# x for the residual sum loaded into image chunks already convolved, with another bank order and a halved last group

**Trace summary.** The page is one execution under the profiler, slowest core; times in us unless marked ns, Lnnn a source line. Parts: engine busy times, 40 slices in busy tenths (PEclk is TensorE's granted clock), DMA queues, the critical chain, the costliest instruction groups (busy, mean ns, idle before and its releaser), DMA issues.

```text
span 336.5 us, 5542 instructions; the slowest of 8 cores (333.5 to 336.5 us)
## 1 busy us (share of the span) xinstructions
PE 263.9 (78%) x2338; PEld 134.1 (40%) x2338; DVE 214.9 (64%) x302; ACT 184.7 (55%) x200; POOL 3.2 (1%) x7
## 2 busy tenths in 40 slices
PE   0020000799999999999999999999999999999840
PEld 0000000753444555444445555444445544444440
DVE  0767787936566666666666666666666666665541
ACT  1020000178786677777767666777767777777400
POOL 0010000200000000000000000000000000000000
PEclk9999999979999999999999999999999999999995
DMA  7999999300000254555555444444454545444466
GB/s 212 307 332 317 334 339 308 128 0 2 0 2 30 88 138 129 137 135 137 134 134 133 126 126 127 125 127 126 140 149 146 138 135 145 139 134 129 130 196 242
DMA packets 12744, 50.95 MB, mean 151 GB/s; under 512 B 2000, under 2 KB 2352, under 8 KB 10800
## 3 DMA queue, kind: packets, MB, share of 16 engines
q1 hardware_dynamic: 11664, 50.34, 51.1%
q10 hardware_dynamic: 1056, 0.27, 0.4%
HBM read 33.82 MB, written 16.78 MB: 150 GB/s over the span
## 4 chain that ended last, share of the span: by engine, by line
PE 74%; DMA 20%; DVE 2%; issue 1%; SPq 0%; POOLq 0%; DVEq 0%; POOL 0%; ACT 0%
PE yps L351 35%; PE hps L340 31%; DMA image<-x 16%; PE zps L372 8%; DMA sums<-xo 2%; DMA out<-sums 2%; DVE sums L305 1%; DVE stats L312 1%; DVE mv L268 1%; SPq L167 0%; POOLq L76 0%; POOL rstd L204 0%; ACT ysb L223 0%; DVEq L267 0%; DVE dist L261 0%
## 5 line engine op out<-in xcount | busy, mean ns | idle before, releaser
L214 ACT ACTIVATE hid<-hps,b 128x1024 f32<-128x1024 f32 x128 | 135.8, 1111 | 43.4 <-PE hps L340 43.4
L351 PE MATMUL yps<-hid,w 128*64 128x512 f32 x512 | 123.8, 605 | 0.0
L298 DVE STREAM_TRANSPOSE image<-ysb 128x512 f32<-128x512 f32 x64 | 68.1, 1065 | 85.6 <-ACT ysb L223 85.6
L223 ACT ACTIVATE ysb<-yps,b 128x512 f32<-128x512 f32 x64 | 44.1, 689 | 29.1 <-PE yps L351 29.1
L340 PE MATMUL hps<-xhi,w1hi 64*128 64x512 f32 x256 | 57.7, 446 | 2.2 <-POOL w1lo L207 2.2
L351 PEld LDWEIGHTS yps<-hid,w 128*64 128x64 f32 x512 | 31.1, 136 | 60.0 <-issue 60.0
L312 DVE BATCH_NORM_STATS2 stats<-image 128x6 f32<-128x512 f32 x64 | 39.6, 681 | 19.3 <-DMA image<-x 19.3
L340 PE MATMUL hps<-xhi,w1lo 64*128 64x512 f32 x256 | 51.4, 395 | 0.0
L340 PE MATMUL hps<-xlo,w1hi 64*128 64x512 f32 x256 | 51.2, 394 | 0.0
L292 DVE SCALAR_TENSOR_TENSOR xlo<-image,nmean,xhi 128x512 fp32r<-128x512 f32 x64 | 48.1, 752 | 2.3
L340 PEld LDWEIGHTS hps<-xhi,w1hi 64*128 64x128 f32 x256 | 24.4, 185 | 38.9 <-DVE xlo L292 27.6
(11 more groups left out here) (31 smaller groups left out, 19.6 us busy)
## 6 DMA issues: line engine op xcount, KB each, us to landing
sums<-xo SPq DMA_DIRECT2D x32, 512.0 KB, 6.4
out<-sums SPq DMA_DIRECT2D x32, 512.0 KB, 4.5
image<-x SPq DMA_DIRECT2D x15, 1024.0 KB, 13.4
image<-x SPq DMA_DIRECT2D x2, 512.0 KB, 11.3
w<-w1t ACTq DMA_DIRECT2D x1, 128.0 KB, 17.4
w<-w2t ACTq DMA_DIRECT2D x1, 64.0 KB, 20.5
alpha<-alphas ACTq DMA_DIRECT2D x1, 48.0 KB, 12.5
cw<-cwt ACTq DMA_DIRECT2D x1, 12.0 KB, 5.7
```

The lines of the kernel that those rows point to most:

```text
L214: nc.scalar.activation(hid[:, c % 2, k], hps[:, k], ACT.Gelu, bias=b1[:, k:k + 1]).then_inc(gelu_done, 1)
L223: nc.scalar.activation(ysb[:, c % 2], yps[:, c % 2], ACT.Identity, bias=b2[:, 0:1]).then_inc(ycopied, 1)
L298: V.transpose(turned(c), ysb[:, c % 2]).then_inc(transposed, 1)
L351: last = T.matmul(yps[i * C:(i + 1) * C, c % 2], w2[:, k], hid[:, c % 2, k, i], start=k == 0, stop=k == KH - 1)
```

**Timings so far.**

- time, median of 3 runs: 338.87 us (338.14 to 339.78)
- the profiled execution, its own time: 338.3 us
- its span, slowest core: 336.5 us
- spans of the 8 cores: 333.5 to 336.5 us
- busy: PE, DVE, ACT: 263.9, 214.9, 184.7 us
- load of x for a group, 512 KB, issue to landing: 6.4 us (median of 32)
- store of a group, 512 KB, issue to landing: 4.5 us (median of 32)
- highest rate of a fortieth of the span, in the loading of the image: 339 GB/s

**Computes.**

```
def _gn(v, G=32, eps=1e-5):            # group norm without scale, 2 channels a group
    ...
h = einsum('bchw,oc->bohw', _gn(x), w1) + b1      # 64 -> 256 channels
h = gelu(h)
y = einsum('bchw,oc->bohw', h, w2) + b2           # 256 -> 64 channels
# y in 4 x 4 patches: rfft2, times a complex weight of each channel, irfft2
y = irfft2(rfft2(patches(y)) * w)                 # a circular convolution in the patch
out = x + y                                       # x: 8 x 64 x 256 x 256, f32
```

**Change tried.** Groups of the first two batches still use `sums`. From the third batch on, x for group g of batch b is loaded into two chunks of `image` that belong to batch b - 2, and the sum is made and stored from there; the four loads of a batch are issued together after the last sum of batch b - 2. The groups of the last batch use the banks of `hps`, `hps`, `yps`, `zps` in this order (before: `zps`, `hps`, `hps`, `yps`), and the first of them no longer waits for the sum before it. The last group is added and stored in two halves.

```diff
-SUMS = 4
+SUMS = 2 * GROUPS
+LAST = BATCHES * GROUPS - 1
-        sums = sb("sums", [P, SUMS, NI, CW])
+        sums = sb("sums", [P, GROUPS, NI, CW])
         def z_of(n):
-            return (zps[:], hps[:, 0], hps[:, 1], yps[:])[max(n - FIRST_LAST, 0) % (BANKS // NI)]
+            return (hps[:, 0], hps[:, 1], yps[:], zps[:])[n - FIRST_LAST] if n >= FIRST_LAST else zps[:]
+        def sum_of(n):
+            b, g = divmod(n, GROUPS)
+            first = (b - 2) * BATCH + g * EVERY
+            return image[:, first:first + EVERY] if b >= 2 else sums[:, g]
             def load_sums(n):
-                sp.dma_start(sums[:, n % SUMS], xo[:, n]).then_inc(xo_in[n % SUMS], 16)
+                sp.dma_start(sum_of(n), xo[:, n]).then_inc(xo_in[n % SUMS], 16)
...
-            for n in range(SUMS):
+            for n in range(GROUPS):
                 load_sums(n)
-            for n in range(groups):
+            for n in range(LAST):
                 sp.wait_ge(z_added, n + 1)
-                sp.dma_start(out[:, n], sums[:, n % SUMS]).then_inc(x_out[n % SUMS], 16)
-                before = n - 1
-                if 0 <= before < groups - SUMS:
-                    sp.wait_ge(x_out[before % SUMS], 16 * (before // SUMS + 1))
-                    load_sums(before + SUMS)
+                sp.dma_start(out[:, n], sum_of(n)).then_inc(x_out[n % SUMS], 16)
+                if 1 <= n <= GROUPS:
+                    sp.wait_ge(x_out[n - 1], 16)
+                    load_sums(n - 1 + GROUPS)
+                if n % GROUPS == GROUPS - 1:
+                    for m in range(n + GROUPS + 1, min(n + 2 * GROUPS, LAST) + 1):
+                        load_sums(m)
+            for i in range(NI):
+                sp.wait_ge(z_added, LAST + 1 + i)
+                sp.dma_start(out[:, LAST, i], sum_of(LAST)[:, i]).then_inc(x_out[LAST % SUMS], 16)
...
             def add_x(n):
...
-                part = sums[:, n % SUMS]
-                V.tensor_tensor(part, z_of(n), part, ALU.add).then_inc(z_added, 1)
+                part = sum_of(n)
+                if n < LAST:
+                    V.tensor_tensor(part, z_of(n), part, ALU.add).then_inc(z_added, 1)
+                else:
+                    for i in range(NI):
+                        V.tensor_tensor(part[:, i], z_of(n)[:, i], part[:, i], ALU.add).then_inc(z_added, 1)
...
             def convolve(n):
...
-                if 1 <= n <= FIRST_LAST:
+                if 1 <= n < FIRST_LAST:
                     pe.wait_ge(z_added, n)
-                elif n >= FIRST_LAST + BANKS // NI:
-                    pe.wait_ge(z_added, n - BANKS // NI + 1)
+                if n == LAST:
+                    pe.wait_ge(z_added, FIRST_LAST)
```

More of the change, by code:

```diff
@@ L32 @@
 EVERY = BATCH // GROUPS
-SUMS = 4
+SUMS = 2 * GROUPS
 FIRST_LAST = (BATCHES - 1) * GROUPS
-BANKS = 8
+LAST = BATCHES * GROUPS - 1
 STAT = 6
@@ L177, in _ @@
                 load(piece)
-            for n in range(SUMS):
+            for n in range(GROUPS):
                 load_sums(n)
-            groups = BATCHES * GROUPS
-            for n in range(groups):
+            for n in range(LAST):
                 sp.wait_ge(z_added, n + 1)
-                sp.dma_start(out[:, n], sums[:, n % SUMS]).then_inc(x_out[n % SUMS], 16)
-                before = n - 1
-                if 0 <= before < groups - SUMS:
-                    sp.wait_ge(x_out[before % SUMS], 16 * (before // SUMS + 1))
-                    load_sums(before + SUMS)
+                sp.dma_start(out[:, n], sum_of(n)).then_inc(x_out[n % SUMS], 16)
[8 more added lines that the diff above has]
+                sp.dma_start(out[:, LAST, i], sum_of(LAST)[:, i]).then_inc(x_out[LAST % SUMS], 16)
             for k in range(SUMS):
-                sp.wait_ge(x_out[k], 16 * (groups // SUMS))
+                sp.wait_ge(x_out[k], 16 * ((LAST + 1) // SUMS + (NI - 1 if k == LAST % SUMS else 0)))
         @block.gpsimd
```

**After the run.** The edit saved 1.7% of the run time.

The changed kernel takes 333.1 us (median of 4 runs, 332.81 to 333.28) beside 339.29 us of the kernel before on the same chip (338.14 to 339.78): a ratio of 0.9828, with a 95% interval from 0.9803 to 0.9852. That is 1.7% less time. The profiled execution took 333.14 us, and its slowest core spans 331.4 us.

What follows compares the result with a forecast made beforehand. TensorE was taken to bound the kernel to about 317 us, then a chain of store, load and add. With both waits gone, 320.57 + 1.6 + 7.7 = 329.9 us against 336.5, 6.6 less: 332.3 us, range 330.4 to 335.0.

Steps and rivals of the forecast that it cites:

- The main part is bound by TensorE and stays as it is: Up to about 317 us: TensorE busy throughout from 200 to 300 us, matmuls and order unchanged, so nothing expected from it.
- The way to be slower that the prediction priced: TensorE's full stretch: six 2 MB load bursts each costing some 1.3 us by contention, 8 us lost, time about 340 us.
- Both DMA waits leave the path: End of kernel: store of group 27 (5.29 us) and load for group 31 (6.17 us) no longer delay the last add.
- TensorE starts group 28 about 1.05 us sooner: End of kernel: group 28 gets a free bank, so TensorE starts after the last transpose (319.49), not add 27 (320.54).
- The stores set the rest: After the adds: five 512 KB stores from 320.57 take 7.7 us at 339 GB/s plus 1.6 us fixed, ending at 329.9.
- the order of issue alone: End of kernel: without stores queueing for bandwidth, issue order would allow an end at 328.4 us.
- fixed cost: Last stores: 1.6 us, an estimate, left from a lone store's 3.1 us, added to the 7.7 us of five stores.
- 6.6 us less: Whole kernel: span end at 329.9 us against 336.5 before, giving a time of 332.3 us.
- the one of before: End of the kernel before: span ending at 336.5 us, 3.1 us after the last add, from which the gain was counted.
- the predicted range: Whole time: 330.4 to 335.0 us around 332.3; chance of being faster by over 0.5% put at 0.92.

**Why the prediction was right.**

The main cause of the gain is that x for the last groups no longer comes late: before, the last add waited for a store and then for a load into the emptied buffer, and with x loaded a batch earlier it waits for neither. With the early loads alone, the bank order and the undivided last group put back, the stretch from the add of group 27 to the end was 11.5 us (mean of the cores), beside 16.2 us in the kernel before and 10.6 us in the changed one: 4.7 of 5.5 us. With bank order and halving alone it was 15.1 us. The whole times of the slowest core say the same more coarsely: by the ratios, 4.0 of 5.8 us stay with the early loads alone, with intervals of 1.3 and 0.8 us to either side.

- *The main part is bound by TensorE and stays as it is.* Right. Between 200 and 300 us TensorE has the same 918 matmuls and no gap, and the add of group 27 starts at 319.21 us instead of 319.17, as a mean of the cores. The way to be slower that the prediction priced, bursts of loads that hold TensorE up, did not come about: the bursts are in the trace, up to 295 GB/s in a fortieth of the span, and cost TensorE nothing. Of the four kernels run side by side later, the two with the bursts got to that add at 318.0 and 318.5 us, the two without at 318.1 and 317.5.
- *Both DMA waits leave the path.* Right. VectorE had waited 6.7 us for x before its last adds, and now it waits only 0.3 us, for TensorE. The two waits are not worth the same. With each load issued right behind an add, into a free chunk, with no wait for a store, the stretch was 13.4 us. So taking away the wait for the store brought 1.6 us (15.1 to 13.4), and taking the load out of the last microseconds 2.8 us (13.4 to 10.6). The Trainium skill's page "DMA: Bandwidth & Descriptors", section "Rules for kernel authors", says to issue a DMA early and to wait for it late; these runs agree: the 2.8 us is what issuing late cost here, with the buffer free in both.
- *TensorE starts group 28 about 1.05 us sooner.* Right: the add of group 28 starts 1.44 us after that of group 27, before 2.50. The changed bank order and the halving together were worth 0.9 us of the end beside the early loads. The trace of the kernel without them shows a hole of 1 us in the stores where group 28 came late; how much of the 0.9 us is this hole and how much the undivided last group was not tried.
- *The stores set the rest.* Right, but by less than the sum had it: the queue of stores was put 1.5 us beyond what the order of issue alone would allow (329.9 against 328.4), and with two of the last stores left out, and every add kept, the stretch was 0.8 us shorter. Five stores were put at 7.7 us, by the 339 GB/s of the loading, and 1.6 us of fixed cost. Measured, they move at about 400 GB/s, so 6.6 us for 2.62 MB; on the slowest core 9.3 us lie between the end of add 27 (322.14) and the end (331.4), so the fixed cost, with a short pause among the stores, is about 2.7 us. The rate was too low and the fixed cost too small, and the two errors cancel: 10.55 us were predicted from the start of add 27 to the end, and 10.61 were measured. That this term came out so close is luck.
- *6.6 us less.* Measured 6.2 us (339.29 - 333.1), and 5.5 us in the end of the profiled executions. The term that was too large is the one of before: the sum went by the slowest core, whose end of 17.15 us was the longest of the eight, where the mean was 16.16. The sum also went by the time at which one core got to the add of group 27; the slowest core of the changed kernel got there 1.6 us later (320.95 against 319.35), so its span ended at 331.4 us and not at the predicted 329.9. The time of 333.1 us lies inside the predicted range.

**What to carry to other kernels.**

When the last operation of a kernel waits for a load into a buffer that a store has to empty first, count both transfers as serial time, and look for memory that is already dead, here the chunks of a batch that has been convolved. The gain is less than the sum of the two: 5.3 us of store and 6.2 us of load left the path, and the end came 5.5 us sooner, because the adds and then the other stores were next. Taking the wait for the store away is not enough if the load still leaves among the last stores: here the free buffer brought 1.6 us and the load far ahead another 2.8. To weigh a change at the end of a kernel on several cores, measure from a common event near the end to the end on every core, since the time at which cores get there scatters by as much as such a change: within one execution by 1.6 to 6.5 us in the six profiles of this case.

**What the runs showed of the hardware.**

- Stores alone moved faster than the loading at the start: 396 GB/s over the four microseconds from 325 to 329 of the changed kernel's slowest core (381 to 406 in single ones). In the loading the same core reached at most 354 GB/s in the stretches of four microseconds from 10 to 58 us (one other core 370 in one of them), and 328 to 338 in its steady slices of 8.3 us; single microseconds went up to 377. The Trainium skill's page "DMA: Bandwidth & Descriptors", section "Where 436 GB/s comes from", puts a limit of about 358 GB/s for a core on transfers between HBM and SBUF: over four microseconds the loading of this core stays below it, these stores do not. No run here shows whether the two cores of a pair stored at the same moment.
- A load of 512 KB issued among the last stores cost more than its bytes: 2.8 us of the end, where 400 GB/s would make it 1.3. While it began, the DMA engines of the slowest core were busy for 0.74 to 0.92 of the time and moved 86 to 201 GB/s. Issuing it, right behind a store, took SyncE 0.4 to 1.6 us on the eight cores, and the stretch to the end was shortest (12.2 us) on the core with the 0.4 and longest (14.1 us) on the one with the 1.6. Whether reading and writing hold each other up there, the load's reading is slow to start, or the issue is what costs, no run separates.
